# Paged attention: four heads share one turned chunk for the new keys, and GpSimd splits the queries

### What does this kernel compute?

```python
kc = k_cache[block_table].reshape(bsz, L, HK, D)        # L = 512, HK = 8, D = 128
vc = v_cache[block_table].reshape(bsz, L, HK, D)
k_all = jnp.concatenate([kc, k], axis=1)
v_all = jnp.concatenate([vc, v], axis=1)
valid_c = jnp.arange(L)[None, :] < cache_seqlens[:, None]
valid = jnp.concatenate([valid_c, jnp.ones((bsz, seqlen), dtype=bool)], axis=1)
scores = jnp.einsum('bqhd,bkhd->bhqk', q, k_all) * SCALE
probs = jax.nn.softmax(jnp.where(valid[:, None, None, :], scores, -1e+30), axis=-1)
o = jnp.einsum('bhqk,bkhd->bqhd', probs, v_all)
```

### Which lines change?

The turned chunk that holds the new keys is no longer made for every head. Odd steps keep the new keys ahead of the cached pages and even steps behind them, so that the new keys of two neighbouring heads lie side by side in the probabilities; two products with an identity then turn the new keys of four heads into one 128-row chunk (four heads of 32 keys), which ScalarE copies out once for the four. The turns and the value products of one head are four chunks of cached keys each. The new values are multiplied by four products of 32 rows, each in its own quarter of the array's rows, and added to the four heads' products in four banks; ScalarE takes the four heads' values in one instruction. The scores' banks overlap: the middle bank is shared by even and odd steps, so the scores come as three passes of one end and then three of the middle. The split of the queries goes from ScalarE and VectorE, half a batch at a time, to GpSimd, a batch at a time. The page numbers are bounded on the chip by one VectorE instruction in place of a check at run time. The core of the diff:

```diff
-            sp.dma_start(keys[:, j, :, :].rearrange("p h s -> p (h s)"),
+            sp.dma_start(keys[:, j + 1, :, :].rearrange("p h s -> p (h s)"),
+        v.tensor_scalar(self.pages[:, :], self.pages[:, :], 0, PAGES - 1, ALU.max, ALU.min).then_inc(self.pages_ready, 1)
+        v.wait_ge(self.pages_ready, 1)
-        v.wait_ge(self.pages_ready, 1)
+        v.wait_ge(self.pages_ready, 2)
...
-        keys = (tables.keys_0, sb("keys_1", [P, NPP + 1, HK, S]))
-        vals = sb("vals", [P, 2, NPP // 4 + 1, HK * D])
+        NEW = 4
+        keys = (tables.keys_0, sb("keys_1", [P, NPP + 2, HK, S]))
+        vals = sb("vals", [P, 2, NPP // 4, HK * D])
+        vals_new = sb("vals_new", [P, 2, HK // NEW, D])
         queries, outs = x_res[:, 0:2, :], x_res[:, 2:4, :]
         q_hi = sb("q4_hi", [P, 2, HQ * S], F32R)
         q_lo = sb("q4_lo", [P, 2, HQ * S], F32R)
...
-        mask = sb("mask", [P, 2, KEYS])
-        probs = sb("probs4", [P, 4, KEYS])
+        mask = sb("mask", [P, 2, S + KEYS])
+        probs = sb("probs4", [P, 4, 2 * KEYS])
-        probs_t = sb("probs4_t", [P, 2, 5, P])
-        p_score = ctx.enter_context(nc.psum_tensor("p4_score", [P, 2, 2 * E], F32))
-        p_turn = ctx.enter_context(nc.psum_tensor("p4_turn", [P, 8, P], F32))
-        p_val = ctx.enter_context(nc.psum_tensor("p4_val", [P, 2, E], F32))
+        probs_t = sb("probs4_t", [P, 2, 4, P])
+        probs_nt = sb("probs4_nt", [P, 2, P])
+        p_score = ctx.enter_context(nc.psum_tensor("p4_score", [P, 3 * E], F32))
+        p_turn = ctx.enter_context(nc.psum_tensor("p4_turn", [P, 4, P], F32))
+        p_val = ctx.enter_context(nc.psum_tensor("p4_val", [P, NEW, E], F32))
...
-        FROM = E - A_KEYS
+        LONG, SHORT = 9 * PSIZE, 8 * PSIZE
+        HAS = (slice(1, NPP + 2), slice(0, NPP + 1))
+        ENDS = (slice(0, LONG), slice(SHORT, KEYS))
+        MIDDLES = (slice(LONG, KEYS), slice(0, SHORT))
+        FROM = (E - LONG, E + KEYS - LONG)
+        score_at = lambda n, part: p_score[:, FROM[n] + part.start:FROM[n] + part.stop]
+        probs_of = lambda i: probs[:, i // 2 % 4, i % 2 * KEYS:(i % 2 + 1) * KEYS]
...
+                        sp.wait_ge(q_lo_ready, b - 1)
-                    sp.dma_start(queries[:, slot, :], mine[:, KW:KW + HQ * S]).then_inc(done, 16)
+                    sp.dma_start(queries[:, slot, :], mine[:, KW:KW + HQ * S]).then_inc(q_in[slot], 16)
+                    sp.dma_start(keys[slot][:, 0:NPP + 2:NPP + 1, :, :].rearrange("p n h s -> p n (h s)"), bc(mine[:, 0:KW], 1, [P, 2, KW])).then_inc(done, 16)
...
-                    sp.dma_start(vals[P - S:P, slot, NPP // 4, :], v_new[bass.ds(row, S), :]).then_inc(v_new_in[slot], 16)
+                    new = v_new[bass.ds(row, S), :].rearrange("t (q h d) -> h t q d", h=NEW, d=D)
+                    sp.dma_start(vals_new[:, slot, :, :].rearrange("p q d -> p (q d)"), new).then_inc(v_new_in[slot], 16)
...
                         hold_wait(1)
                     for n in range(NPP // 4):
                         gather(vals[:, slot, n, :], rows_now[:, slot, n:n + 1], v_flat, vals_gathered[slot])
+
+                    pool.wait_ge(q_in[slot], 16 * m + 16)
+                    if not first:
+                        pool.wait_ge(scores_done, (b - 1) * HK)
+                    hold_wait(0)
+                    nc.gpsimd.tensor_copy(q_hi[:, slot, :], queries[:, slot, :]).then_inc(q_hi_ready, 1)
+                    pool.wait_ge(q_hi_ready, b + 1)
+                    nc.gpsimd.tensor_tensor(q_lo[:, slot, :], queries[:, slot, :], q_hi[:, slot, :].bitcast(F32),
+                                            ALU.subtract).then_inc(q_lo_ready, 1)
             body(0, True)
             _loop(pool, 1, B // 2, lambda m: body(m, False))
...
                     act.wait_ge(kq_in[slot], LOADS * m + LOADS)
                 if not (isinstance(r, int) and r < 2):
                     act.wait_ge(scores_done, r - 1)
-                if k % 4 == 0:
-                    nc.scalar.activation(half_heads(q_hi, slot, k // 4), half_heads(queries, slot, k // 4), ACT.Copy).then_inc(q_hi_ready, 1)
-                nc.scalar.activation(k_hi[:, i % 2, :].rearrange("p (n s) -> p n s", s=S), keys[slot][:, :, k, :], ACT.Copy).then_inc(k_hi_ready, 1)
+                nc.scalar.activation(k_hi[:, i % 2, :].rearrange("p (n s) -> p n s", s=S), keys[slot][:, HAS[i % 2], k, :], ACT.Copy).then_inc(k_hi_ready, 1)
             def exponent(m, i):
                 r = m * RB + i
                 act.wait_ge(masked, r + 1)
-                nc.scalar.activation(probs[:, i % 4, :], probs[:, i % 4, :], ACT.Exp, bias=low[:, i % 4:i % 4 + 1],
+                nc.scalar.activation(probs_of(i), probs_of(i), ACT.Exp, bias=low[:, i % 4:i % 4 + 1],
                                      scale=-1.0, accum_out=total[:, i % 4:i % 4 + 1]).then_inc(exp_done, 1)
             def take_turned(m, i):
...
                 act.wait_ge(turned, r + 1)
                 if not (isinstance(r, int) and r < 2):
                     act.wait_ge(val_done, r - 1)
-                nc.scalar.activation(probs_t[:, i % 2, :, :], p_turn[:, 0:5, :], ACT.Copy).then_inc(turned_taken, 1)
-
-            def take_values(m, i):
-                r = m * RB + i
-                slot, k = i // HK, i % HK
-                act.wait_ge(val_done, r + 1)
-                if k == 0 and not (isinstance(m, int) and m == 0):
+                nc.scalar.activation(probs_t[:, i % 2, :, :], p_turn[:, :, :], ACT.Copy).then_inc(turned_taken, 1)
+
+            def take_turned_new(m, q):
+                n = m * QUADS + q
+                act.wait_ge(new_turned, n + 1)
+                if not (isinstance(n, int) and n < 2):
+                    act.wait_ge(new_done, n - 1)
+                nc.scalar.activation(probs_nt[:, q % 2, :], p_turn[:, 0, :], ACT.Copy).then_inc(new_taken, 1)
+
+            def take_values(m, q):
+                n, slot, half = m * QUADS + q, q // 2, q % 2
+                act.wait_ge(new_done, n + 1)
+                if half == 0 and not (isinstance(m, int) and m == 0):
                     act.wait_ge(out_stored[slot], 32 * m)
-                nc.scalar.activation(outs[:, slot, k * P:(k + 1) * P], p_val[:, i % 2, 0:P], ACT.Copy).then_inc(out_ready, 1)
+                nc.scalar.activation(half_heads(outs, slot, half).rearrange("p (h n) -> p h n", h=NEW), p_val[:, :, 0:P],
+                                     ACT.Copy).then_inc(out_ready, 1)
+
+            def late(m, i):
+                take_turned(m, i)
+                if i % NEW == NEW - 1:
+                    take_turned_new(m, i // NEW)
+
+            def later(m, i):
+                if i % NEW == NEW - 1:
+                    take_values(m, i // NEW)
             def body(m, first):
                 for i in range(RB):
                     split_hi(m, i)
                     step_of(m, i - 2, first, exponent)
-                    step_of(m, i - 4, first, take_turned)
-                    step_of(m, i - 5, first, take_values)
+                    step_of(m, i - 4, first, late)
+                    step_of(m, i - 5, first, later)
             body(0, True)
             act.wait_ge(wo_in, 16)
...
             def split_lo(m, i):
                 r = m * RB + i
                 slot, k = i // HK, i % HK
-                if k % 4 == 0:
-                    v.wait_ge(q_hi_ready, 4 * m + i // 4 + 1)
-                    v.tensor_tensor(half_heads(q_lo, slot, k // 4), half_heads(queries, slot, k // 4),
-                                    half_heads(q_hi, slot, k // 4).bitcast(F32), ALU.subtract).then_inc(q_lo_ready, 1)
                 v.wait_ge(k_hi_ready, r + 1)
-                v.tensor_tensor(k_lo[:, i % 2, :].rearrange("p (n s) -> p n s", s=S), keys[slot][:, :, k, :],
+                v.tensor_tensor(k_lo[:, i % 2, :].rearrange("p (n s) -> p n s", s=S), keys[slot][:, HAS[i % 2], k, :],
                                 k_hi[:, i % 2, :].rearrange("p (n s) -> p n s", s=S).bitcast(F32), ALU.subtract).then_inc(k_lo_ready, 1)
             def mask_scores(m, i):
...
-                if not (isinstance(r, int) and r < 4):
-                    v.wait_ge(turned, r - 3)
+                if i % NEW == 0 and not (isinstance(r, int) and r < 8):
+                    v.wait_ge(new_turned, m * QUADS + i // NEW - 1)
                 v.memset(wait_carrier[:, i % 4:i % 4 + 1], 0.0)
-                v.tensor_tensor_reduce(out=probs[:, i % 4, :], in0=p_score[:, i % 2, FROM:FROM + KEYS], in1=mask[:, i // HK, :],
+                v.tensor_tensor_reduce(out=probs_of(i), in0=score_at(i % 2, slice(0, KEYS)), in1=mask[:, i // HK, S - i % 2 * S:S - i % 2 * S + KEYS],
                                        scale=1.0, scalar=3e38, op0=ALU.add, op1=ALU.min,
                                        accum_out=low[:, i % 4:i % 4 + 1]).then_inc(masked, 1)
...
             def scores(m, i):
                 r = m * RB + i
                 slot, k = i // HK, i % HK
-                if k % 4 == 0:
```

(102 more changed lines are left out.)

### What did one profiled run look like?

One profiled execution on the slowest core, in us unless ns is written; L12 is line 12 of the kernel. 1 busy time (PEld: TensorE's weight loads), 2 busy tenths in 40 slices (PEclk: granted clock), 3 DMA queues, 4 the chain that ended last, 5 costly groups with the idle time before them and its releaser, 6 DMA issues. The chain is left out here.

```text
span 1860.3 us, 35463 instructions
## 1 busy us (share of the span) xinstructions
PE 1733.4 (93%) x11016; PEld 1509.3 (81%) x11016; DVE 1063.2 (57%) x2851; ACT 999.1 (54%) x2501; POOL 461.4 (25%) x388
## 2 busy tenths in 40 slices
PE   3897999999998899999959999999999999989999
PEld 3786888888887788888848999999999999867775
DVE  8303322332223547777757888888888888834442
ACT  3223222222222146667658888888888888732220
POOL 1012110211020225566522223222322222211210
PEclk9998999999999999999979999999999999989999
DMA  7521011101110234434468878887888778365411
GB/s 239 177 97 63 1 62 62 62 0 62 62 57 1 88 130 129 127 105 127 150 232 278 272 250 275 280 270 253 269 280 270 259 263 281 129 192 172 137 44 45
DMA packets 232477, 290.65 MB, mean 156 GB/s; under 512 B 19018, under 2 KB 175082, under 8 KB 232426
## 3 DMA queue, kind: packets, MB, share of 16 engines
q1 hardware_dynamic: 213994, 222.89, 37.3%
q0 software_dynamic: 18432, 67.12, 10.4%
HBM read 237.43 MB, written 50.41 MB: 155 GB/s over the span
## 5 line engine op out<-in xcount | busy, mean ns | idle before, releaser
L1465 PE MATMUL p_val<-probs_t,vals 128*128 128x128 f32 x2560 | 329.5, 276 | 0.0
L1465 PEld LDWEIGHTS p_val<-probs_t,vals 128*128 128x128 f32 x2560 | 307.9, 193 | 0.0
L1400 DVE CUSTOM_DVE_ANT_0 probs<-p_score,mask 128x544 f32<-128x544 f32 x256 | 184.5, 721 | 64.0 <-issue 64.0
L1331 ACT ACTIVATE probs<-probs,low 128x544 f32<-128x544 f32 x256 | 190.9, 746 | 34.4 <-DVE low L1400 23.3
L1450 PE MATMUL p_turn<-cst,probs 128*128 128x128 f32 x1024 | 157.8, 277 | 29.1 <-ACT probs_t L1339 23.5
L1388 DVE TENSOR_TENSOR wo_lo<-keys,wo_hi 128x544 fp32r<-128x544 f32 x256 | 183.5, 717 | 0.0
L1326 ACT ACTIVATE wo_hi<-keys 128x544 fp32r<-128x544 f32 x256 | 166.6, 651 | 28.5 <-PE p_score L1442 26.9
L649 DVE SCALAR_TENSOR_TENSOR probs<-p_score,cst 128x512 f32<-128x512 f32 x16 | 11.1, 691 | 295.7 <-PE p_score L742 295.7
L1339 ACT ACTIVATE probs_t<-p_turn 128x640 f32<-128x640 f32 x256 | 175.0, 684 | 1.0 <-PE p_turn L1451 1.0
L450 PE MATMUL p_tile<-w_hi,y_hi 128*128 128x512 f32 x384 | 158.8, 414 | 6.3 <-ACT v_out L974 3.8
L1450 PEld LDWEIGHTS p_turn<-cst,probs 128*128 128x128 f32 x1024 | 113.0, 141 | 53.0 <-issue 48.8
(11 more groups left out here) (208 smaller groups left out, 4054.5 us busy)
## 6 DMA issues: line engine op xcount, KB each, us to landing
keys<-in_k_pages SPq DMA_DIRECT2D x512, 128.0 KB, 2.9
qk_new<-stage SPq DMA_DIRECT2D x80, 256.0 KB, 2.3
x_res<-qk_new SPq DMA_DIRECT2D x32, 512.0 KB, 3.7
o_new<-x_res SPq DMA_DIRECT2D x32, 512.0 KB
w_raw<-in_w_vkq_t SPq DMA_DIRECT2D x12, 1024.0 KB, 5.5
w_raw<-in_w_qkv_t SPq DMA_DIRECT2D x10, 1024.0 KB, 8.3
toep<-kpad SPq DMA_DIRECT2D x32, 256.0 KB, 4.6
w_raw<-in_w_dense_t SPq DMA_DIRECT2D x8, 1024.0 KB, 5.4
```

Of the source, the lines that this page charges most:

```text
L1331: nc.scalar.activation(probs[:, i % 4, :], probs[:, i % 4, :], ACT.Exp, bias=low[:, i % 4:i % 4 + 1], scale=-1.0, accum_out=total[:, i % 4 ...
L1400: v.tensor_tensor_reduce(out=probs[:, i % 4, :], in0=p_score[:, i % 2, FROM:FROM + KEYS], in1=mask[:, i // HK, :], scale=1.0, scalar=3e38, ...
L1465: mm = pe.matmul(p_val[:, i % 2, 0:P], vals[:, slot, n, cols], probs_t[:, i % 2, n, :], start=(n == 0), stop=(n == 4))
```

### What were the times without the change?

| what | value |
|---|---|
| median of 3 runs | 1863.75 us (1860.69 to 1864.62) |
| the profiled execution, its own time | 1862.17 us |
| its span in the profile | 1860.3 us |
| PE busy | 1733.4 us (93%) |
| PEld busy | 1509.3 us (81%) |
| DVE busy | 1063.2 us (57%) |
| ACT busy | 999.1 us (54%) |
| POOL busy | 461.4 us (25%) |

### Did it help?

The edit cost 2.6% of the run time.

The kernel became slower. The changed kernel took 1911.37 us (median of 8 runs, 1909.86 to 1912.24), the kernel before 1863.19 us (median of 8 beside them): a ratio of 1.0259 with a 95% interval of 1.0248 to 1.027, or 48 us. All of it lies in the paged attention: from the first to the last of ScalarE's 256 copies of turned chunks it takes 1679.2 - 964.0 = 715.2 us after and 1631.9 - 964.4 = 667.5 us before, 47.7 us apart.

A forecast was written before the change was run, and what follows sets the result against it. TensorE, busy 96.71 of 100 us in attention, was taken to set the pace; likeliest +0.1 us a quad times 64, about +6 us, plus some 3 us at the start, gave 1872 us, range 1832 to 1902 us.

The forecast's parts named there:

- the sum: Paged attention, per quad: passes, round trip and shrinking waits together -0.5 to +0.6 us, likeliest +0.1, times 64 about +6 us.
- What TensorE saves: TensorE per quad: 1.3 us of turns and value products dropped, new products added; net 0.75 us less to 0.05 us more.
- The round trip: Before the new keys' turn, TensorE waits for ScalarE's copy of the fourth head's chunks, standing still about 0.8 us a quad.
- Other waits shrink by 0.2 to 0.5 us a quad: TensorE's other waits in attention shrink when ScalarE and VectorE lose the query split, say 0.2 to 0.5 us.
- The start: Start of attention: the first queries, split only after GpSimd's gathers, add some 3 us.
- The way to the other side: Row tiles side by side, round trip hidden in existing waits: 0.5 us less a quad, about 1832 us; faster 0.40.

### Why was the prediction wrong?

The direction of the sum was slightly towards slower, 6 us by the quads (groups of four heads, 64 in all) and 3 us by the start, and 48 us were measured. The main cause of the outcome is two new losses, which the runs took apart: undoing the extra round trip alone (TensorE stands until ScalarE has copied a head's chunks, before it may turn the new keys of the quad) brought the changed kernel from 1911.37 to 1878.05 us (33 us), giving the split of the queries back from GpSimd to ScalarE and VectorE alone brought it to 1890.22 us (21 us), and both together to 1857.77 us, 6 us under the kernel before. What is left of the change then, the shared chunk and the row tiles above all, is a small gain; the two losses are nine times as large.

*What TensorE saves.* Right for the passes, with a cost left out. The prediction put 1.3 us a quad away and 0.55 to 1.35 us back for the two new groups of products. With both losses undone they measured 0.37 us (turn) and 0.43 us (values), so 0.5 us a quad net, inside its -0.75 to +0.05 us. But the fourth head's value products, which now stand between two groups of passes of another tile size, took 1.09 us in place of 0.81 us, in every quad alike and with nothing to wait for. The sum had no term for these 0.28 us; with them some 0.2 us a quad is left, which is still inside the range.

*The round trip.* Right in kind: the prediction forecast that TensorE would stand still ahead of the turn of the new keys until ScalarE had copied the fourth head's chunks, 0.8 us a quad. The wait was 0.54 us (19.3 us in 36 times), and putting that turn one step later on TensorE won 0.52 us a quad. Only the size was off. A likely reason is that TensorE comes to that point later than its bare passes of 1.3 us say, because it has waits of its own on the way (12.1 us of them in 400 us before, 24.5 us after), so that less of the chain was left to wait for; this was not tested.

*Other waits shrink by 0.2 to 0.5 us a quad.* This is the step that failed. The prediction said that VectorE and ScalarE, relieved of the split of the queries, would let TensorE wait less. With the split given back to them alone the kernel got faster by 21 us, so that the move cost 0.33 us a quad where the sum took 0.2 to 0.5 us off; the difference, 34 to 53 us in 64 quads, is as large as the whole miss of 39 us. ScalarE was relieved (951.1 us busy after, 999.1 before). VectorE was not: GpSimd's subtraction of 2.46 us and its cast of 1.03 us held a key subtraction for 2.89 us in place of 0.72 and a normalisation for 1.21 us in place of 0.50, 2.9 us in each batch of eight steps, against the 1.4 us of two query splits that VectorE was spared. TensorE's other waits on ScalarE did not shrink but doubled, from 12.1 to 24.5 us in 400 us, and fell to 5.2 us when the queries were taken off GpSimd. The rows showed VectorE at 83% and in the chain between scores and exponent; the prediction counted GpSimd as nearly idle (26.67 of 100 us) and gave its work no price in VectorE's time. The Trainium skill's page "SBUF — State Buffer" says in its section "Who interferes with whom" that a VectorE instruction with two SBUF inputs and a GpSimd instruction that reads SBUF exclude each other for the whole instruction. The trace agrees but for 0.14 us at most: the key subtraction has two SBUF inputs, takes 0.72 us by itself and ended 0.58 us after GpSimd's subtraction.

*The start.* The change was to add some 3 us, the first queries being split behind GpSimd's gathers. It cost nothing visible: TensorE's first scores waited 13.5 us for the queries' remainder, where they had waited 14.4 us before for the keys'.

*The way to the other side.* The prediction's way to a faster kernel was that the row tiles run side by side and that the round trip hides in waits that were there already, 0.5 us less a quad. The row tiles did run side by side: four of their passes start within 0.02 us. Even so, without the round trip and with the queries put back, the quad gained no more than 0.1 us (6 us over 64 quads). Of the 0.5 us that the passes saved, the 0.28 us at the changes of tile size took the larger part; that another order of the passes would win them back was not tried, and the last 0.1 us is not accounted for.

### What carries over to other kernels?

Work moved to an idle engine is priced at what it does to the engine that it holds up: look for the instruction of VectorE that will run beside it, and count nearly the whole of GpSimd's instruction as time that VectorE loses (here 2.17 us beside a subtraction of 2.46 us, and 0.71 us beside a cast of 1.03 us). Before a product is added that reads what another engine must first clear away, write down where that engine stands in its own order at that moment; one step later most of the same wait was gone, which won 33 us. When passes of another tile size are put between others, price the changes too: here 0.28 us a quad against the 0.5 us that was saved. And when two changes are made together, undo each alone and both: here the two losses add up to 54.5 us against 53.6 us measured, so they are separate; and a gain of 6 us where the passes alone say 32 us is the sign that a third cost is left.

### What did the runs show of the hardware that was not expected?

An instruction of VectorE that is held up by GpSimd has no idle time before it in the records; it is just longer (2.89 us, idle before 0.0), and the engine counts as busy. VectorE's busy time rose by 48 us in a kernel that gives it less to do.

Row tiles of 32 rows ran side by side, and the price was at the change of tile size. The eight passes of one quad, with both losses undone, in three short windows (PE, PEld, clock, DMA share, GB/s; the count is of passes that touch the window):

```profile
1298.33:1298.37 0.04, 0.03 (x4) 0.03 (x4) 1.00 0.30 102
1298.37:1298.55 0.18, 0.18 (x4) 0.18 (x8) 1.00 0.28 97
1298.55:1298.58 0.03, 0.03 (x8) 0.03 (x4) 1.00 0.29 102
```

Four passes, one in each quarter of the array's rows, start within 0.02 us, and the other four start together 0.21 us later. With the step behind them the eight took 0.43 us, where eight passes of 128 rows take 0.9 us at 0.112 us each ((1.06 - 0.28) / 7 between starts). Their weight loads come in the same two groups of four and take 0.31 us for eight, against 0.97 us. In its section "The mechanism" the Trainium skill's page "TensorE: Matmul & The Clock Gate" says that a weight load overlaps with matmuls in flight only where the rows of the array differ. The trace agrees for rows that differ, since four loads and four matmuls of different rows lie over each other; that loads of the same rows do not overlap can't be read from these records, in which the end of a matmul is modelled. From a group of passes to one of another tile size the step was 0.20 to 0.21 us (0.205 us from the values to the passes of 32 rows, in each of 39 quads), with no other engine to wait for in that place.

With GpSimd's split added to the kernel before, the clock of TensorE fell 17 times in the 32 batches of the stage, at one of them to 0.57 for about 4 us after the engine had been busy 1.46 and then 0.81 of 2 us, while in the changed kernel, where TensorE's waits were 0.9 us at the longest, it was granted in full (1.00 in the windows of 100 us from 1000 to 1600 us). The same move to GpSimd cost 21 us in one kernel and 72 us in the other.
